# Joining and routing in a mixture-of-experts kernel: routing in pieces between the next chunk's sums, five groups, last chunk first, loads during attention

## The edit

Constants and the first three chunks' attention outputs are loaded to kept tiles from within attention; the chunks are taken from the last to the first, the order in which attention stores them. The groups are positions (0), (1, 2), (3, 4), (5, 6), (7). A group's routing is cut into `scale_scores`, `choose` and `weigh`, which stand between VectorE's work for the chunk after the next; the choice is made on the scaled scores and no longer on the softmax. GpSimd gathers the rows of the first two slots at the end of `join_and_route`.

```diff
@@ sequence_attention
+    PREFETCHED_AT = 26
+                if n == PREFETCHED_AT:
+                    for tile, name in ((keep.ident, "ident"), (keep.wr, "w_r"), (keep.wo, "w_o"), (keep.ln2, "ln2"), (keep.plan, "plan")):
+                        src = io[name].rearrange("(k p) o -> p k o", p=P) if name in ("w_r", "w_o") else io[name]
+                        sp.dma_start(tile[:], src).then_inc(keep.loaded, 16)
+                    for i in range(3):
+                        c = NC - 1 - i
+                        for b in range(2):
+                            sp.wait_ge(stored[b], 16 * (ROUNDS.index((1, c, b)) // 2 + 1))
+                        sp.dma_start(keep.ya[i][:], io["ya"][c * CH:(c + 1) * CH, :].rearrange("(t p) f -> p t f", p=P)).then_inc(keep.ya_in[i], 16)
@@ join_and_route
-    GROUPS = ((0,), (1, 2), (3, 4, 5), (6, 7))
+    GROUPS = ((0,), (1, 2), (3, 4), (5, 6), (7,))
+    def chunk_at(i):
+        return NC - 1 - i
@@ sync
-            load(0)
-            sp.dma_start(ident[:], io["ident"]).then_inc(loaded, 16)
...
-            for c in range(1, 3):
-                load(c)
@@ gpsimd
             pool.wait_ge(scattered, 16 * 2 * NT)
+            pool.wait_ge(rows_known, 1)
+            for s in range(2):
+                for t in range(TT):
+                    gather_rows(pool, io, keep, keep.rows[s], s, t).then_inc(keep.rows_in[s], 16)
             for b in range(2):
                 pool.wait_ge(expert_in[b], 16)
@@ tensor
-            for c in range(NC - 1, NC):
-                rank(closes[c])
+            rank(G - 1)
@@ scalar
             for c in range(NC + 1):
+                if c + 1 < NC:
+                    high_part(c + 1)
                 if c - 1 in closes:
                     roots(closes[c - 1])
-                if c + 1 < NC:
-                    high_part(c + 1)
+                if c - 2 in closes:
+                    rows(closes[c - 2])
                 if c >= 1:
                     keep_scores(c - 1)
                 if c < NC:
                     high_rows(c)
+                if c - 2 in closes:
+                    exps(closes[c - 2])
+                if c < NC:
                     squares(c)
-                if c - 1 in closes:
-                    exps(closes[c - 1])
-                    rows(closes[c - 1])
+            rows(G - 1)
+            exps(G - 1)
@@ vector
+            def scale_scores(g):
+                at, n = group_tiles(g), size(g)
+                dve.wait_ge(root_done, g + 1)
...
+                chain.step(dve.tensor_tensor(lg[:, at, :], lg[:, at, :], spread(r2[:, at], 2, E), ALU.mult))
+                chain.step(dve.tensor_reduce(most[:, 0:n], lg[:, at, :], AX.X, ALU.max))
+            def choose(g):
+                at, n = group_tiles(g), size(g)
+                best(g, lg[:, at, :], picks[:, 0, 0:n])
+                chain.step(dve.scalar_tensor_tensor(w8[:, 0:n], picks[:, 0, 0:n], -3e38, lg[:, at, :], ALU.mult, ALU.add))
+                dve.tensor_tensor(lg[:, at, :], lg[:, at, :], spread(most[:, 0:n], 2, E), ALU.subtract).then_inc(shifted, 1)
+                dve.wait_ge(shifted, g + 1)
+                chain.step(dve.tensor_reduce(most[:, 0:n], w8[:, 0:n], AX.X, ALU.max))
+                best(g, w8[:, 0:n], picks[:, 1, 0:n])
...
+            def weigh(g):
+                at, n = group_tiles(g), size(g)
+                dve.wait_ge(exps_done, g + 1)
+                chain.step(dve.tensor_reduce(total[:, 0:n], lg[:, at, :], AX.X, ALU.add))
+                chain.step(dve.tensor_tensor(w8[:, 0:n], lg[:, at, :], pick[:, 0:n], ALU.mult))
...
+                chain.step(dve.scalar_tensor_tensor(one[:, 0:n], total[:, 0:n], 1e-9, one[:, 0:n], ALU.mult, ALU.add))
...
             for c in range(NC + 1):
+                if c - 3 in closes:
+                    put(closes[c - 3])
+                if c + 1 < NC:
+                    low_part(c + 1)
                 if c - 1 in closes:
                     mean_squares(closes[c - 1])
-                if c + 1 < NC:
-                    low_part(c + 1)
+                if c - 2 in closes:
+                    scale_scores(closes[c - 2])
                 if c < NC:
                     add(c)
+                if c - 2 in closes:
+                    choose(closes[c - 2])
+                if c < NC:
                     low_rows(c)
+                if c - 2 in closes:
+                    weigh(closes[c - 2])
                 if c >= 1:
                     keep_scores(c - 1)
-                if c - 2 in closes:
-                    put(closes[c - 2])
-                if c - 1 in closes:
-                    route(closes[c - 1])
+            put(closes[NC - 2])
+            scale_scores(G - 1)
+            choose(G - 1)
+            weigh(G - 1)
             put(G - 1)
+def gather_rows(pool, io, keep, rows, slot, t):
+    return pool.indirect_dma_start(rows[:, t, :], None, io["sorted_rows"], bass.IndirectOffsetOnAxis(keep.rows_at[:, t, slot:slot + 1], 0))
@@ experts, gpsimd
-            gather_rows(0)
-            gather_rows(1)
             for b in range(2):
                 pool.memset(prod[b][:], 0.0).then_inc(blank, 1)
```

More of the change, by code:

```diff
@@ L1241, in join_and_route @@
         y = keep.y
-        ident = m.sb("jr_ident", [P, P])
-        wo = m.sb("jr_wo", [P, KC, C])
+        ident, wo, wr, ln2, plan, ya, ya_in, loaded = (keep.ident, keep.wo, keep.wr, keep.ln2, keep.plan, keep.ya, keep.ya_in,
+                                                       keep.loaded)
         woh = m.sb("jr_woh", [P, KC, C], F32R)
         wol = m.sb("jr_wol", [P, KC, C], F32R)
-        wr = m.sb("jr_wr", [P, KC, E])
         wrh = m.sb("jr_wrh", [P, KC, E], F32R)
         wrl = m.sb("jr_wrl", [P, KC, E], F32R)
-        ln2 = m.sb("jr_ln2", [P, KC])
-        plan = m.sb("jr_plan", [P, PLAN_COLS])
         before = m.sb("jr_before", [P, P], BF16)
@@ L1253, in join_and_route @@
         pads = m.sb("jr_pads", [P, TT, RW])
-        ya = [m.sb(f"jr_ya{b}", [P, TPC, C]) for b in range(3)]
         ah = [m.sb(f"jr_ah{b}", [P, KC, CH], F32R) for b in range(2)]
@@ L1262, in join_and_route @@
         var = m.sb("jr_var", [P, NT])
+        r2 = m.sb("jr_r2", [P, NT])
         root = m.sb("jr_root", [P, NT])
-        r2 = m.sb("jr_r2", [P, NT])
         tmp = m.sb("jr_tmp", [P, NT])
@@ L1269, in join_and_route @@
         one = m.sb("jr_one", [P, MOST])
+        most = m.sb("jr_most", [P, MOST])
+        total = m.sb("jr_total", [P, MOST])
         top = m.sb("jr_top", [P, MOST])
@@ L1296, in join_and_route @@
         ps_r = m.bank("jr_ps_r")
-        loaded = m.sem("jr_loaded")
         cast_in = m.sem("jr_cast_in")
@@ L1300, in join_and_route @@
         pads_stored = m.sem("jr_pads_stored")
-        ya_in = [m.sem(f"jr_ya_in{b}") for b in range(3)]
         high_done = m.sem("jr_high_done")
@@ L1316, in join_and_route @@
         lg_kept = m.sem("jr_lg_kept")
+        r2_done = m.sem("jr_r2_done")
+        hn_done = m.sem("jr_hn_done")
         ms_done = m.sem("jr_ms_done")
         root_done = m.sem("jr_root_done")
-        r2_done = m.sem("jr_r2_done")
-        hn_done = m.sem("jr_hn_done")
+        rows_known = m.sem("jr_rows_known")
         steps = m.sem("jr_steps")
@@ L1338, in _, with load @@
         def _(sp):
-            def load(c):
-                sp.dma_start(ya[c % 3][:], io["ya"][c * CH:(c + 1) * CH, :].rearrange("(t p) f -> p t f", p=P)).then_inc(ya_in[c % 3], 16)
-            load(0)
-            sp.dma_start(ident[:], io["ident"]).then_inc(loaded, 16)
[L1344 to L1347, removed]
-            for c in range(1, 3):
-                load(c)
+            def load(i):
+                at = slice(chunk_at(i) * CH, (chunk_at(i) + 1) * CH)
+                sp.dma_start(ya[i % 3][:], io["ya"][at, :].rearrange("(t p) f -> p t f", p=P)).then_inc(ya_in[i % 3], 16)
             sp.wait_ge(set_up, 4)
@@ L1362, in _ @@
             pool.memset(pads[:], 0.0).then_inc(set_up, 1)
-            pool.iota(hn[:, :, C + E:RW].bitcast(U32), [[P, NT]], base=0, channel_multiplier=1).then_inc(set_up, 1)
+            pool.iota(hn[:, :, C + E:RW].bitcast(U32), [[-CH, NC], [P, TPC]], base=(NC - 1) * CH, channel_multiplier=1).then_inc(set_up, 1)
             pool.wait_ge(set_up, 3)
@@ L1413, in turn_y @@
                     for it in range(TPC):
-                        last = pe.transpose(ps_h[:, k * CH + it * P:k * CH + (it + 1) * P], y[:, c * TPC + it, k * P:(k + 1) * P], ident[:])
+                        last = pe.transpose(ps_h[:, k * CH + it * P:k * CH + (it + 1) * P], y[:, chunk_at(c) * TPC + it, k * P:(k + 1) * P], ident[:])
                 last.then_inc(y_turned, 1)
@@ L1494, in squares @@
                     t = c * TPC + it
-                    last = act.activation(junk[:, it, :], y[:, t, :], ACT.Square, accum_out=sq[:, t:t + 1])
+                    last = act.activation(junk[:, it, :], y[:, chunk_at(c) * TPC + it, :], ACT.Square, accum_out=sq[:, t:t + 1])
                 last.then_inc(sq_done, 1)
@@ L1516, in rows @@
```

(55 more changed lines are left out.)

## The program it belongs to

```python
x = x + y @ wo.T
flat = _rmsnorm(x, ln2_w).reshape(-1, Cx)
probs = jax.nn.softmax(flat @ router_w.T, axis=-1)
tp, ti = jax.lax.top_k(probs, TOPK)
tp = tp / (jnp.sum(tp, axis=-1, keepdims=True) + 1e-09)
weights = jnp.sum(tp[..., None] * jax.nn.one_hot(ti, NE, dtype=flat.dtype), axis=1)
out = jnp.zeros_like(flat)
for e in range(NE):
    hh = jax.nn.silu(flat @ w1[e].T) * (flat @ w3[e].T)
    out = out + weights[:, e:e + 1] * (hh @ w2[e].T)
return x + out.reshape(Bx, Tx, Cx)
```

## Where the time went without the edit

| | |
|---|---|
| median of 3 runs | 2606.47 us (2605.55 to 2610.79) |
| profiled execution | 2604.19 us, span 2602.4 us |
| mean granted TensorE clock | 0.942 |
| TensorE busy | 2266.1 us, 87% |
| VectorE busy | 2099.1 us, 81% |
| ScalarE busy | 1917.2 us, 74% |
| GpSimd busy | 406.6 us, 16% |

### Its profile

One profiled execution on the slowest core, in us unless ns is written; L12 is line 12 of the kernel. 1 busy time (PEld: TensorE's weight loads), 2 busy tenths in 40 slices (PEclk: granted clock), 3 DMA queues, 4 the chain that ended last, 5 costly groups with the idle time before them and its releaser, 6 DMA issues. The chain is left out here.

```text
span 2602.4 us, 46181 instructions
## 1 busy us (share of the span) xinstructions
PE 2266.1 (87%) x17563; PEld 1938.3 (74%) x17563; DVE 2099.1 (81%) x3509; ACT 1917.2 (74%) x3294; POOL 406.6 (16%) x446
## 2 busy tenths in 40 slices
PE   6379999999999768699999999999863399999997
PEld 5278998999999657466666666666552399999997
DVE  4889999999999877588999888888554277777775
ACT  2689999999999444577888888888653266666774
POOL 0000000000000000100000000000116645444453
PEclk8789999999999979799999999999976699999999
DMA  6023224314302157641211212131122766666663
GB/s 156 2 50 75 64 61 91 68 44 95 75 30 54 44 159 200 149 112 59 84 63 63 72 54 84 54 113 55 33 83 98 191 215 204 201 202 204 208 212 97
DMA packets 110019, 271.77 MB, mean 104 GB/s; under 512 B 27808, under 2 KB 72864, under 8 KB 98016
## 3 DMA queue, kind: packets, MB, share of 16 engines
q0 software_dynamic: 33072, 153.41, 21.7%
q1 hardware_dynamic: 76720, 115.27, 14.6%
HBM read 218.66 MB, written 83.67 MB: 116 GB/s over the span
## 5 line engine op out<-in xcount | busy, mean ns | idle before, releaser
L530 ACT ACTIVATE ga_above<-ga_s1b,s 128x512 bf16<-128x512 f32 x1024 | 635.8, 708 | 39.8 <-DVE ga_pos L601 32.9
L507 PE MATMUL ga_acc<-ge,ga_pos 128*128 128x195 bf16 x4096 | 392.9, 249 | 77.8 <-DVE ga_pos L601 73.5
L1193 DVE TENSOR_REDUCE sa_mx<-sa_ps_n 128x1 f32<-128x512 f32 (+2 forms) x576 | 368.9, 644 | 106.4 <-PE sa_ps_n L1076 59.8
L507 PEld LDWEIGHTS ga_acc<-ge,ga_pos 128*128 128x128 bf16 x4096 | 352.3, 98 | 81.0 <-DVE ga_pos L601 75.5
L507 PE MATMUL ga_acc<-gf,ga_neg 128*128 128x195 bf16 x4096 | 393.3, 249 | 13.9 <-DVE ga_neg L607 13.4
L1177 ACT ACTIVATE sa_ps_s<-sa_ps_s 128x512 f32<-128x512 f32 (+1 forms) x576 | 316.3, 549 | 117.7 <-PE sa_ps_s L1097 94.1
L1216 DVE TENSOR_TENSOR sa_pl<-sa_ps_s,sa_ph 128x512 fp32r<-128x512 f32 (+1 forms) x576 | 364.7, 636 | 10.5 <-ACT sa_ph L1185 9.7
L507 PEld LDWEIGHTS ga_acc<-gf,ga_neg 128*128 128x128 bf16 x4096 | 348.8, 98 | 26.8 <-DVE ga_neg L607 23.5
L1185 ACT ACTIVATE sa_ph<-sa_ps_s 128x512 fp32r<-128x512 f32 (+1 forms) x576 | 323.2, 561 | 16.9
L601 DVE TENSOR_TENSOR ga_pos<-ga_above,edge 128x2048 bf16<-128x2048 bf16 x216 | 262.2, 1214 | 8.1 <-ACT ga_above L530 7.4
L607 DVE TENSOR_TENSOR ga_neg<-ga_pos,edge 128x2048 bf16<-128x2048 bf16 x216 | 262.1, 1213 | 0.0
(11 more groups left out here) (309 smaller groups left out, 4785.3 us busy)
## 6 DMA issues: line engine op xcount, KB each, us to landing
sorted_rows<-sa_zeros SPq DMA_DIRECT2D x16, 2120.0 KB, 7.7
edge<-adj POOLq DMA_DIRECT2D x27, 1024.0 KB, 8.2
ga_s1b<-s_rows SPq DMA_DIRECT2D x32, 256.0 KB, 4.2
sa_qa<-q_high SPq DMA_DIRECT2D x64, 128.0 KB, 3.3
ga_edge<-adj POOLq DMA_DIRECT2D x5, 1024.0 KB, 9.5
va<-pq_va SPq DMA_DIRECT2D x16, 260.0 KB, 5.9
gp_space<-x SPq DMA_DIRECT2D x8, 512.0 KB, 4.7
ga_out<-x SPq DMA_DIRECT2D x8, 512.0 KB, 4.1
```

What stands on the lines that cost most here:

```text
L507: last = pe.matmul(acc[h % 2][:, it * 512 + r * GW:it * 512 + (r + 1) * GW], mask[:, n % MASKS, j, it * P:(it + 1) * P], g[:, jt * H + h, ...
L530: last = act.activation(above[quad % ABOVES][:, j, :], s1b[:, h, :], ACT.Relu, bias=keep.s[:, QUAD * n + j, 0, h:h + 1])
L1193: dve.tensor_reduce(mx[n % 2][:, it, kc:kc + 1], ps_n[f % 2][:, 0:cols], AX.X, ALU.max).then_inc(part_max[f % 2], 1)
```

## On the chip

Faster: a run takes 0.97% less time than it did.

The changed kernel takes 2583.01 us, the median of four runs (2579.61 to 2584.50), against 2607.26 us; the ratio is 0.9903, with a 95% interval of 0.9886 to 0.9921. The profiled execution took 2582.63 us with a span of 2580.9 us, 21.5 us under the span before. The medians of the timed runs differ by 24.3 us. TensorE's busy time is the same (2266.6 us, before 2266.1), and so are those of VectorE and ScalarE within 3.3 us; the time came out of waits.

What follows compares the result with a forecast made beforehand. The stretch between attention and experts was taken as one chain ending in GpSimd's scatters. About 20 us gained (8 to 9 us earlier places, 11.7 us wait) less about 2.5 us gave 17.5 us: 2589 us, range 2581 to 2598.

Steps and rivals of the forecast that it cites:

- What bounds the stretch: Between attention and the experts: one chain, beginning with wait for loads and ending with GpSimd's 64 scatters, one per 1.27 us.
- Start of joining: First load to TensorE's start: with chunks and constants already in SBUF, TensorE starts about 5.5 us earlier.
- Shorter chunk steps: Chunk steps before the second group: routing spread over VectorE's gaps saves about 4 us, less what the later put costs.
- the second group's places: Input to GpSimd's second group of scatters: 8 to 9 us earlier, from the earlier start and shorter steps together.
- The wait of 11.7 us: GpSimd's wait for the third group's places: vanishes nearly entirely, as new groups close two chunks apart.
- The hitch of GpSimd: GpSimd's issue from the second group on: 3.5 us, counted on top of 74 us of issue.
- The four gathers of the first two slots' rows: Ahead of joining's closing barrier: 5.1 us of gathers, ScalarE then waiting some 3.5 us for constants; net cost about 2.5 us.
- The way to the other side: Chunk steps: ScalarE's row scaling and extra routing stretch each towards 13 us, GpSimd starves; about 2612 us, slower 0.03.

Runs made afterwards that it cites:

- two other kernels with the same groups and pieces: The changed kernel with its loads issued at the start of joining again (2590.21 us), and the changed kernel with the row gathers behind the barrier (2583.00 us).

## Looking back

### Why the prediction was right in its direction, and what its sum missed

**Main cause.** The kernel became 24.3 us faster (2607.3 to 2583.0 us), and the traces show 21.8 us of it: GpSimd's line of 64 scatters, one per 1.27 us, starts its second group earlier and from there on runs without a wait for places. Counted from GpSimd's first row in joining, the second group's first scatter moved from 67.2 to 55.2 us, a wait of 11.7 us for the third group's places vanished, and the last scatter ended at 128.8 in place of 155.8 us. Behind it 5.1 us were lost, so that the next stage's critical work, GpSimd's adding of y to the output, started 21.8 us earlier; the profiled spans differ by 21.5 us. The time lies inside the stated range of 2581 to 2598 us, 6 us below the 2589 us that the sum gave.

**What bounds the stretch** was said rightly: a chain from the loads over the chunk steps to GpSimd's scatters. Every part of the change that delays this line when it is undone costs about as much at the end. With four groups again the adding starts 6.1 us later and the kernel takes 2588.0 us; with each routing in one piece again, 7.3 us and 2589.9 us; with the loads at the start of joining again, 7.1 us and 2590.2 us; all against 2583.0 us. The five groups alone, in the kernel before, gave 2599.3 us against 2606.7 us, although they add a routing.

**Start of joining, put at 5.5 us: about right.** TensorE's first transpose there moved from 5.2 us behind GpSimd's first row to 0.25 us ahead of it, 5.4 us in all. VectorE's first residual sum moved from 14.9 to 9.9 us behind that row, 5.0 us. With the loads put back into the changed kernel TensorE started 5.9 us later, the first residual sum stood 6.6 us later, the second group 7.0 us, and the time was 7.2 us longer. Some 0.7 us of this go with TensorE's clock and not with its start. The granted clock came up from 0.50 to 1.00, which takes the matmuls of 128x256 from 0.41 to 0.28 us, and by these durations it did so at 1894.8 in the kernel before, at 1890.3 in the changed one and only at 1896.6 with the loads put back; from TensorE's start to the first residual sum these three took 9.7, 10.2 and 10.9 us. So the term is worth 5 to 7 us, and nothing shows that the forecast had it too small.

**Shorter chunk steps, put at about 4 us less the cost of the later put, some 3 us: undersized.** This is the term that the sum had wrong. From the first residual sum to the second group's first scatter it took 52.3 us before and 45.3 us after, 7.1 us less. With each routing in one piece again it took 50.4 us, so cutting the routing into pieces is worth 5.1 us here. The other 2 us belong to what that kernel still has of the change, such as the choice made on scaled scores and the chunks taken from the last; no run separates these. The five groups have no part in it: alone in the kernel before they left it at 52.4 us. With the start of joining the second group's places came 12 us earlier, where 8 to 9 us were forecast. The routings are now inside the gaps that VectorE and TensorE had in each step: from chunk 0's residual sum to chunk 7's it took 67.0 us, before 77.2 us, and 75.0 us with the routing in one piece.

**The wait of 11.7 us, expected to vanish nearly entirely: it did.** It needed both parts. Five groups with unbroken routings left 3.5 us of it in the kernel before and 2.9 us in the changed one; four groups with routings in pieces left 6.6 us. The third group's places are ready 0.01 us after the second group's last scatter ends, so the wait is gone without any slack, and two other kernels with the same groups and pieces show 0.5 and 0.6 us in place of the usual gap of 0.3.

**The hitch of GpSimd, expected to stay: it vanished, 3.5 us.** The hitch is one scatter that lasted longer than the rest. VectorE's 4.6 us split of the first expert's weights (their low part, 128x4308) holds the indirect DMA that GpSimd issues in its course. Before, that was a scatter of 4.43 us in place of 0.97:

```profile
2026.10 4.43 POOL L1373 DMA_INDIRECT sorted_rows<-jr_hn,jr_place_at  x1 [0.30 <-issue]
```

```profile
2025.05 4.64 DVE L1659 TENSOR_TENSOR expert_low<-expert_raw,expert_high 128x4308 fp32r<-128x4308 f32 x1 [24.38 <-ACT expert_high L1535]
```

With a last group of 8 scatters the split begins at 2011.34, 0.36 us after the last of them has ended, and falls into a wait. The forecast had not looked for this; it is luck. Put back on GpSimd's issue by holding the split until the scatters had landed, it stretched a gather to 5.34 us, and the kernel took 2586.2 us in one run.

**The four gathers of the first two slots' rows, moved ahead of the barrier and put at 2.5 us net: wrong.** With them behind the barrier again the kernel took 2583.0 us, the same. The term was worked out for ScalarE's first work in the experts. ScalarE did start 3.5 us behind GpSimd's first row there (2029.74 to 2033.25), as forecast, but it isn't on the chain. The chain runs through GpSimd, for which the gathers lie on the way on either side of the barrier. What was lost behind the scatters is something the forecast left out: the last scatters' landing, 7.2 us in place of about 2 (before, GpSimd idled 8.87 us behind its last scatter, of which the barrier takes 6.8 us by the changed kernel's trace). They are issued right behind 4.4 MB of expert weights (two tiles of 128x4308 f32) and land after them: the second of the two, issued at 1999.77, takes 14.6 us to land, and the scatters are through at 2018.16. GpSimd and the DMA share in stretches of 2 us in the changed kernel (stretch, its length, busy us and instructions of TensorE, its weight loads, VectorE, ScalarE and GpSimd, granted clock, DMA share, GB/s):

```profile
2008.00:2010.00 2.00, 0.00 (x0) 0.00 (x0) 0.00 (x0) 2.00 (x1) 1.40 (x2) 0.50 1.02 379
2010.00:2012.00 2.00, 0.00 (x0) 0.00 (x0) 0.66 (x1) 1.31 (x1) 0.97 (x1) 0.50 0.91 243
2012.00:2014.00 2.00, 0.00 (x0) 0.00 (x0) 2.00 (x1) 0.00 (x0) 0.00 (x0) 0.50 0.96 353
2014.00:2016.00 2.00, 0.00 (x0) 0.00 (x0) 1.99 (x1) 0.00 (x0) 0.00 (x0) 0.50 0.74 204
2016.00:2018.00 2.00, 0.00 (x0) 0.00 (x0) 0.00 (x0) 0.00 (x0) 0.00 (x0) 0.50 0.06 19
```

The DMA engines stay busy for 5 us after GpSimd's last scatter ended at 2010.98; the wait ends at 2018.16. Holding VectorE's split back left the wait at 6.7 us, so the split is not its cause. In the changed kernel with four groups again, whose last group has 16 scatters and whose DMA share is down from 1.05 to 0.25 at 2014, ten us ahead of the last scatter's end, the wait was 2.0 us. The Trainium skill, page "DMA: Bandwidth & Descriptors", section "Two DMAs through the same engine are not ordered", says that descriptors within one queue of a DMA engine start in order; that agrees with scatters which land behind the weights issued ahead of them, though no run here changed the queue or the order of the two.

**The sum.** Forecast were 5.5 and about 3 us for the earlier second group, 11.7 us for the wait, less 2.5 us: 17.5 us. The traces show 5.0 and 7.1 us for the second group, 11.4 us for the wait (a gap of 0.3 us is left of the 11.7) and 3.5 us for the hitch, less 5.1 us for the landing: 21.8 us, up to rounding. So the 4 us by which the traces exceed the sum are those of the chunk steps, 7.1 us in place of about 3. The other misses are the hitch that went (3.5 us) and the gathers' cost that never came (2.5 us) on one side, and the landing (5.1 us) on the other; that they nearly cancel is luck. The medians show another 2.5 us (24.3 us in place of 21.8) that no stage of the traces holds; the profiled execution of the kernel before, 2604.2 us, lies 3.1 us under that kernel's median.

**The way to the other side**, ScalarE's row scaling and the routing stretching each step to about 13 us, was kept small: the mean step took 9.6 us, before 11.0 us. TensorE in the changed kernel around the routing of the second group (start, duration, engine, line, operation, wait), and below it stretches of 2 us with the columns as above:

```profile
1929.24 1.09 PE L1422 MATMUL jr_ps_h<-ident_kept,y 128*128 128x128 f32 x8 [2.24 <-DVE y L1564]
...
1931.29 0.59 PE L1436 MATMUL jr_ps_l<-ident_kept,jr_lt 8*128 8x8 f32 x4 [0.95 <-ACT jr_lt L1494]
...
1933.14 0.24 PE L1446 MATMUL jr_ps_r<-jr_chosen,jr_before 128*128 128x64 bf16 x1 [1.26 <-DVE jr_sofar_b L1615]
```

```profile
1928.00:1930.00 2.00, 0.76 (x7) 0.77 (x8) 1.90 (x5) 2.00 (x6) 0.00 (x0) 1.00 0.00 0
1930.00:1932.00 2.00, 0.92 (x8) 0.59 (x5) 1.73 (x9) 2.00 (x5) 0.00 (x0) 0.79 0.01 4
1932.00:1934.00 2.00, 0.86 (x12) 0.86 (x13) 1.86 (x7) 1.97 (x4) 0.00 (x0) 0.50 0.00 0
...
1936.00:1938.00 2.00, 2.00 (x12) 2.00 (x11) 1.86 (x5) 1.76 (x2) 0.67 (x1) 0.50 0.01 4
1938.00:1940.00 2.00, 2.00 (x16) 1.53 (x15) 0.90 (x3) 0.21 (x1) 1.39 (x3) 1.00 0.19 68
```

ScalarE's scaling costs TensorE 0.95 us here. The choice, on which TensorE's count of places waits 1.26 us, and the sum, 2.24 us, cost more. After these waits the granted clock is at 0.50, the lower of its two levels (1.2 GHz), until it is back at 1.00 (2.4 GHz) by 1938. Steps with such a stretch took 10.7 to 11.5 us, the others 7.4 to 8.9 us. How much of that is the clock and how much the waits was not taken apart.

### What to carry to other kernels

Where an engine issues a long row of small DMAs, count its issues from the end backwards: from the point where it is never starved the end is fixed, and only an earlier start of that unbroken run gains. Size the groups that feed it so that producing one takes no longer than issuing the one ahead of it. Then look at what the chain runs through behind the stage: here it was the same engine's next work and not the first matmul, and the landing of the last DMAs took 5 us longer when they were few and stood right behind a big transfer.

### What the runs showed of the hardware

An indirect DMA that GpSimd issues while VectorE subtracts two SBUF tiles of 128x4308 in one 4.64 us instruction took 4.43, 5.37 and 5.34 us in place of 0.97 to 0.99, and in all three cases it ended 0.84 to 0.87 us after VectorE did. The Trainium skill, page "SBUF — State Buffer", section "Who interferes with whom", says that a VectorE instruction with two SBUF inputs contends with a GpSimd instruction that reads SBUF; the traces agree. The same section reports that `tensor_tensor` was not seen to stall a DMA, which it puts down, as inferred, to `tensor_tensor` taking only the shared read side while descriptor generation needs the write side; for these indirect DMAs the measurement differs, and it decides.

Putting the loads of the constants and the first three chunks back to the start of joining moved TensorE's first transpose there by 5.9 us against GpSimd's first row (from 0.25 us ahead of it to 5.63 us behind it), and the kernel's median by 7.2 us.

The start of joining itself lay anywhere from 1881.0 to 1886.1 us in the profiles of kernels that have the same stages ahead of it, apart from a few loads. The cause was not looked for; it is why the experiments are compared from GpSimd's first row on.
